# Splitting the later weights during cross-attention, loading them ready, masking self-attention keys by head parity, and accumulating the expert outputs over all experts in PSUM

## The edit

All weights that the third and fourth stages use are packed into one tensor `wall` of 16 parts. In each of the 16 cross-attention batches one part (1280 columns) is loaded, split (high part by ScalarE in two pieces, low part by GpSimd) and stored to DRAM, both parts; the later stages load split weights. The cross-attention output is split before it is stored, and loaded split. The loads of the first weights, of the first tiles of y and of x are issued behind the last scores of cross-attention. In self-attention, y's product (`a1`) runs one tile earlier; the key blocks are gone: keys are masked by the parity of the head only (two copies), and each product takes 32 rows (two heads). In the experts, the hidden layer is multiplied by the gate before it is split, w2 is the stationary operand, and PSUM accumulates over the 8 hidden tiles and all 4 experts; the result is transposed back at the end. The constants are summed by VectorE from w2 and gelu(b1). The hidden layer has a ring of 7 buffers instead of 2.

Cut to its core:

```diff
@@ cross-attention, each batch
+        def load_w(n, index):
+            wait(sp, w_low, n, 1, 0)
+            sp.dma_start(w_raw[:, :], ins["wall"][:, index, :]).then_inc(w_raw_in, 16)
+        def store_w(n, index):
+            wait(sp, w_low, n, 1, 1)
+            sp.dma_start(w_scratch[:, :, index, :].rearrange("q p c -> p q c"), w_split[:, :, :].bitcast(F32)).then_inc(w_out, 16)
...
+                sp.wait_ge(score_out, 32 * B)
+                load_split(sp, W["wout"], w_scratch, WCOLS["wout"][0], W["self_in"][0])
...
+                load_y(sp, W["ysplit"], y_scratch, 0, W["y_in"])
...
+            if ("W", 0) in x:
+                wait(pool, w_high, b, 2, 2)
+                pool.tensor_tensor(w_split[:, 1, :], w_raw[:, :], w_split[:, 0, :].bitcast(F32), ALU.subtract
+                                   ).then_inc(w_low, 1)
...
+                if kind == "W":
...
+                    s = slice(e[1] * WPART // 2, (e[1] + 1) * WPART // 2)
+                    act.activation(w_split[:, 0, s], w_raw[:, s], ACT.Copy).then_inc(w_high, 1)
@@ self-attention
-        for s in range(-2, RT + 4):
-            for name, lag in (("d3n", 4), ("a1", 0), ("d3", 4), ("c1", 2), ("d1", 3), ("b1", 1), ("c1m", 2),
-                              ("a2n", 0), ("b1v", 1), ("a2", 0), ("d2", 3), ("c2", 2), ("b2", 1), ("c3", 2), ("a0", -2)):
+        for s in range(-1, RT + 4):
+            for name, lag in (("d3n", 4), ("a1", -1), ("d3", 4), ("c1", 2), ("d1", 3), ("b1", 1), ("c1m", 2),
+                              ("a2n", 0), ("b1v", 1), ("a2", 0), ("d2", 3), ("c2", 2), ("b2", 1), ("c3", 2)):
...
-            eng.tensor_tensor(kblk[:, z, j, b, :, :], src.unsqueeze(1).to_broadcast([P, 8, L]),
-                              headmask[:, :].unsqueeze(2).to_broadcast([P, 8, L]), ALU.mult).then_inc(done, 1)
...
+                act.activation(qT[:, z, :, :], rows[:, 0:2, :], ACT.Copy).then_inc(S["qT_done"], 1)
+                for u in range(2):
+                    act.activation(kpar[:, z, :, u, :], rows[:, 2:4, :], ACT.Identity, scale=headmask[:, u:u + 1]
+                                   ).then_inc(S["qT_done"], 1)
...
-                        mm = pe.matmul(bank[4 + j][b * L:(b + 1) * L, :], qT[:, z, j, b * L:(b + 1) * L],
-                                       kblk[:, z, j, b, :, :].rearrange("p h s -> p (h s)"), start=True, stop=True)
+                        for g in range(4):
+                            rows = slice(32 * g, 32 * g + 32)
+                            mm = pe.matmul(bank[S_BANK[g]][b * L:(b + 1) * L, j * P:(j + 1) * P], qT[rows, z, j, b * L:(b + 1) * L],
+                                           kpar[rows, z, j, :, b * L:(b + 1) * L], start=True, stop=True)
@@ experts
+        for e in range(1, E4):
+            sp.wait_ge(h_full, 16 * e)
+            load_split(sp, w1, w_scratch, W1_AT[e], w1_in)
+            sp.wait_ge(y_full, 4 * e)
+            sp.wait_ge(c_step, 16 * e)
+            load_split(sp, w2, w_scratch, W2_AT[e], w2_in)
...
+                dve.scalar_tensor_tensor(out=hid[:, m % HRING, :], in0=hid[:, m % HRING, :], scalar=gb[:, e.off, t:t + 1], in1=g,
+                                         op0=ALU.subtract, op1=ALU.mult).then_inc(h_gated, 1)
...
+                dve.scalar_tensor_tensor(out=cacc[:, :], in0=w2[:, t, q, :].bitcast(F32), scalar=gb[:, e.off, t:t + 1],
+                                         in1=cacc[:, :], op0=ALU.mult, op1=ALU.add).then_inc(c_step, 1)
...
-            for r in range(RT + 1):
...
-                for t in range(HT):
-                    mm = split_pair(pe, ybank[r % 3][:, 0:D],
-                                    (lambda q: gbs[:, q, t, :]) if r == 0 else (lambda q: hT[:, t, q, (r - 1) * P:r * P]),
-                                    lambda q: w2[:, t, q, :], t == 0, t == HT - 1)
+        def project(e, half, k):
+            for t in range(HT):
+                if k == 0:
+                    wait(pe, h_done, e, 16, 8 * half + t + 1)
+                mm = split_pair(pe, ybank[half][k][:, :], lambda q: w2[:, t, q, k * P:(k + 1) * P],
+                                lambda q: hT[t][:, q, HALF[half]], e.off == 0 and t == 0, e.off == E4 - 1 and t == HT - 1)
+            mm.then_inc(y_full, 1)
```

More of the change, by code:

```diff
@@ L50 @@
 QK_RING = 4
+WCOLS = {"wout": (0, PAIRS, D), "wqk": (2048, KD, 2 * D), "wvs": (3072, KD, D), "wos": (3584, KD, D)}
+W1_AT, W2_AT = [4096 + 4096 * e for e in range(E4)], [6144 + 4096 * e for e in range(E4)]
+WALL = 4096 + 4096 * E4
+WPART = WALL // B
+HRING = 7
+YRING = 2
+S_BANK = (4, 5, 6, 3)
+HM = 2
+GATE_AT = (6, 7)
 HL3 = ((0, 0), (0, 1), (1, 0))
@@ L81, in plan_x @@
             at += X_UNITS[c]
+            if c in X_AT["W"] and has_a:
+                ev += [("W", X_AT["W"].index(c))]
             if c == X_AT["P3"] and has_b:
@@ L159, with load_y, load_split @@
 assert NUSE % 2 == 0
+def load_y(sp, ysplit, y_scratch, rt, y_in):
+    for q in range(2):
+        sp.dma_start(ysplit[:, rt % YRING, q, :, :, :].bitcast(F32).rearrange("p a b l -> p a (b l)"),
+                     y_scratch[q, :, :, 2 * rt:2 * rt + 2, :].rearrange("p a b l -> p a (b l)")
+                     ).then_inc(y_in[rt % YRING], 16)
+def load_split(sp, to, w_scratch, at, arrived):
+    k, width = to.shape[1], to.shape[3]
+    for q in range(2):
+        sp.dma_start(to[:, :, q, :].bitcast(F32), w_scratch[q].rearrange("p n c -> p (n c)")[:, at:at + k * width]
+                     .rearrange("p (k n) -> p k n", k=k)).then_inc(arrived, 16)
 class Batch:
@@ L440, in block_0 @@
     split_of = [wq, wk, W["wv"]]
+    wspare = wraw[:, 1, :].rearrange("p (r h n) -> p r h n", r=2, h=2)
+    qk_stage = [t[:, r, :, :] for t in (qk_own, wspare) for r in range(2)]
     first = Batch(0)
@@ L809, in half @@
                     wait(act, keys_done, b, 4, g + 1)
+                    if b.turn is None and b.off == 0 and g == 0:
+                        for s in range(QK_RING):
+                            act.wait_ge(F.qk_out[s], 16 * (4 * PAIRS // QK_RING))
                     wait(act, pv_done, b, 26, z - 13)
@@ L1500, in block_3 @@
     y_full = sem("y_full")
-    y_got = sem("y_got")
-    y_add = sem("y_add")
-    c_add = sem("c_add")
-    g_cur = sem("g_cur")
+    y_out = sem("y_out3")
+    c_full, c_done, x2_plus = sem("c_full"), sem("c_done"), sem("x2_plus")
+    f_full = sem("f_full")
     fin_done = sem("fin_done")
     out_done3 = sem("out_done3")
-    def experts(eng, body):
-        body(Batch(0), True)
-        with eng.Fori(0, E4 - 2) as turn:
-            body(Batch(1, turn), True)
-        body(Batch(E4 - 1), False)
+    experts = [Batch(e) for e in range(E4)]
+    HALF = [slice(half * 512, half * 512 + 512) for half in range(2)]
     block = ctx.enter_context(nc.Block())
@@ L1580, in _, with gelu, high @@
-        experts(act, body)
+            act.activation(rT[:, HALF[half]], rT_bank[half][0:E4, :], ACT.Copy).then_inc(rT_out, 1)
+        act.wait_ge(b_in, 48)
+        act.activation(gb[:, :, :], b1[:, :, :], ACT.Gelu).then_inc(gb_done, 1)
+        for e in experts:
+            lag = HRING - 1 if e.off == 0 else 3
+            def gelu(m):
+                z, t = m % HRING, m % HT
+                wait(act, h_full, e, 16, m + 1)
+                wait(act, h_done, e, 16, m + 1 - HRING)
+                act.activation(hid[:, z, :], hbank[m % 2][:, :], ACT.Gelu, bias=b1[:, e.off, t:t + 1]).then_inc(h_gelu, 1)
+            def high(m):
+                half, t = divmod(m, HT)
+                wait(act, h_gated, e, 16, m + 1)
+                act.activation(hT[t][:, 0, HALF[half]], hid[:, m % HRING, :], ACT.Copy).then_inc(h_high, 1)
+            for m in range(2 * HT + lag):
+                if m < 2 * HT:
+                    gelu(m)
+                if e.off == 0 and m == 2:
+                    act.wait_ge(g_max, 1)
+                    act.activation(gate[:, :, :], gate[:, :, :], ACT.Exp).then_inc(g_exp, 1)
+                if e.off == 0 and m == 6:
+                    act.wait_ge(gateT_full, 1)
+                    act.activation(gate_rows[:, :], gate_bank[0:E4 * RT, 0:P], ACT.Copy).then_inc(gateT_out, 1)
+                if m >= lag:
+                    high(m - lag)
@@ L1602, in link @@
             dve.wait_ge(dve_step, chain[0])
-        def rank_of(e):
+        link(dve.tensor_reduce(top[:, :, :], logit[:, :, :], AX.X, ALU.max))
+        dve.tensor_tensor(gate[:, :, :], logit[:, :, :], top[:, :, :].to_broadcast([P, RT, E4]), ALU.subtract
+                          ).then_inc(g_max, 1)
+        for e in range(E4):
             mine = logit[:, :, e:e + 1]
@@ L1670, in _ @@
-        experts(dve, body)
+        link(dve.tensor_scalar(rank[:, :, :], rank[:, :, :], 2.0, None, ALU.is_lt))
+        dve.wait_ge(g_exp, 1)
+        link(dve.tensor_tensor(gate[:, :, :], gate[:, :, :], rank[:, :, :], ALU.mult))
+        link(dve.tensor_reduce(gsum[:, :, :], gate[:, :, :], AX.X, ALU.add))
+        link(dve.reciprocal(gsum[:, :, :], gsum[:, :, :]))
```

(101 more changed lines are left out.)

509 lines of the change are left out of this document (191 added, 318 removed).

## The program it belongs to

```python
x = x + xattn(ctx_1024, layernorm(x), mask)   # 16 batches, 64 rows each, 1601 context rows, 16 heads of 64
x = x + attn(layernorm(x))                    # causal, 16 heads of 16, with rope, 64 rows per batch
x = x + ffn(layernorm(x))                     # 4 experts, top 2, hidden 1024

# attn
scores = einsum('bhtd,bhsd->bhts', q, k)
probs = softmax((scores + mask) / sqrt(16))
out = einsum('bhts,bhsd->bhtd', probs, v)     # then @ W_o.T + b_o

# ffn: every expert is computed for every row
h = gelu(einsum('nd,edh->enh', xf, w1) + b1)
y = einsum('enh,ehd->end', h, w2) + b2
c = einsum('eh,ehd->ed', gelu(b1), w2) + b2
out = einsum('nk,nkd->nd', gates, y_sel - c_sel + c_sum)
```

## Baseline

| | |
|---|---|
| device time, median of 3 runs | 2026.56 us (2021.78 to 2028.35) |
| the profiled execution's own time | 2034.34 us |
| span of its profile | 2032.5 us |
| PE busy | 1900.3 us (93%) |
| DVE busy | 1346.3 us (66%) |
| ACT busy | 947.0 us (47%) |
| POOL busy | 619.8 us (30%) |
| last product of cross-attention ends | about 1623.6 us |
| first product of self-attention begins | 1631.46 us |
| last wait before the experts begins (the router's weight, DMA, 3.61 us) | 1807.70 us |
| PE busy in 1500 to 1600 us (cross-attention) | 98.05 us of 100, granted clock 1.00 |
| PE, DVE, POOL busy in 1700 to 1750 us (self-attention) | 40.10, 40.56, 38.29 us of 50, granted clock 0.90 |
| PE busy in 1850 to 1900 us (experts) | 46.95 us of 50, granted clock 0.97 |

### One profiled run, no edit

The page is one execution under the profiler, slowest core; times in us unless marked ns, Lnnn a source line. Parts: engine busy times, 40 slices in busy tenths (PEclk is TensorE's granted clock), DMA queues, the critical chain, the costliest instruction groups (busy, mean ns, idle before and its releaser), DMA issues. The chain is left out here.

```text
span 2032.5 us, 33329 instructions
## 1 busy us (share of the span) xinstructions
PE 1900.3 (93%) x10868; PEld 1668.3 (82%) x10868; DVE 1346.3 (66%) x3077; ACT 947.0 (47%) x1616; POOL 619.8 (30%) x661
## 2 busy tenths in 40 slices
PE   5889999999999999999999999999999868869998
PEld 4678888888888888888888888888888756648887
DVE  6576767777676767676767767676766358745555
ACT  4545545454545454554545454545454322234443
POOL 3322315050404142332415050404140067611110
PEclk9989999999999999999999999999999978869999
DMA  7620201011111112020201011111101030011100
GB/s 280 229 59 16 51 27 41 26 40 32 34 39 30 41 38 50 15 50 16 50 26 40 26 40 39 30 39 30 52 12 40 5 123 22 1 52 42 43 21 21
DMA packets 111097, 94.94 MB, mean 47 GB/s; under 512 B 70720, under 2 KB 92608, under 8 KB 111040
## 3 DMA queue, kind: packets, MB, share of 16 engines
q1 hardware_dynamic: 111040, 94.19, 16.4%
HBM read 71.11 MB, written 23.07 MB: 46 GB/s over the span
## 5 line engine op out<-in xcount | busy, mean ns | idle before, releaser
L224 PE MATMUL o_bank<-probT,val 128*128 128x512 f32 x2496 | 684.9, 410 | 7.6 <-DVE probT L833 5.0
L224 PE MATMUL s_bank<-keyT,qkT 128*128 128x416 f32 x3072 | 632.3, 355 | 11.5 <-DVE qkT L838 9.7
L224 PEld LDWEIGHTS s_bank<-keyT,qkT 128*128 128x128 f32 x3072 | 570.3, 188 | 44.0 <-issue 11.0
L224 PEld LDWEIGHTS o_bank<-probT,val 128*128 128x128 f32 x2496 | 438.7, 189 | 90.3 <-DVE probT L833 11.6
L798 ACT ACTIVATE prob<-prob,negmax 128x1665 f32<-128x1665 f32 x128 | 216.2, 1689 | 383.1 <-DVE negmax L862 383.1
L833 DVE TENSOR_TENSOR probT<-t_bank,probT 128x512 fp32r<-128x512 f32 x416 | 283.5, 688 | 146.0 <-ACT probT L776 141.2
L776 ACT ACTIVATE probT<-t_bank 128x512 fp32r<-128x512 f32 x416 | 242.8, 591 | 228.5 <-PE t_bank L925 227.3
L857 DVE CUSTOM_DVE_ANT_0 prob<-s_bank,bias 128x416 f32<-128x416 f32 x512 | 296.1, 586 | 67.7 <-PE s_bank L224 66.5
L925 PE MATMUL t_bank<-ident,prob 128*128 128x128 f32 x1664 | 251.3, 274 | 10.6 <-DVE probT L833 6.6
L925 PEld LDWEIGHTS t_bank<-ident,prob 128*128 128x128 f32 x1664 | 205.9, 140 | 52.8 <-DVE probT L833 14.0
L339 POOL TENSOR_TENSOR small<-stats 128x9 f32<-128x9 f32 (+1 forms) x32 | 7.0, 218 | 702.4 <-DVE stats L305 702.4
(11 more groups left out here) (187 smaller groups left out, 1965.3 us busy)
## 6 DMA issues: line engine op xcount, KB each, us to landing
stage<-in_ctx SPq DMA_DIRECT2D x48, 512.0 KB, 3.7
qk_scratch<-qk_stage SPq DMA_DIRECT2D x32, 512.0 KB, 4.0
qk<-qk_scratch SPq DMA_DIRECT2D x16, 1024.0 KB, 6.9
y_scratch<-ystage SPq DMA_DIRECT2D x32, 128.0 KB, 1.7
yraw<-y_scratch SPq DMA_DIRECT2D x8, 512.0 KB, 3.8
stage<-in_w SPq DMA_DIRECT2D x4, 1024.0 KB, 5.0
w2raw<-in_w SPq DMA_DIRECT2D x4, 1024.0 KB, 5.8
mask<-in_mask SPq DMA_DIRECT2D x16, 200.1 KB, 6.8
```

What stands on the lines that cost most here:

```text
L224: mm = pe.matmul(out, weights(a), moving(b), start=first and n == 0, stop=last and n == 2)
```

## Timing with the edit

Run time went down by 0.59%.

The changed kernel takes 2015.16 us (median of 6 runs, 2012.02 to 2016.74) against 2027.45 us for the kernel before (6 runs, 2021.78 to 2029.32): ratio 0.9941, 95% interval 0.9925 to 0.9956. It is faster by 12 us, where 33 us were forecast, and lies 1.2 us above the range.

The account below looks back on a forecast made before the run. TensorE was taken to bound each stage to a different degree, 98% busy in cross-attention and idle at handovers elsewhere. Self-attention -29, experts -11 and cross-attention +5 gave -35 us, rounded to -33 us: 1994 us, range 1976 to 2014 us.

Parts of the forecast that it names:

- Cross-attention, forecast +5 us: Cross-attention: added ScalarE and GpSimd work and the split y mostly fit in idle time; 0.3 us a batch, 5 us in all.
- the way to the other side: Cross-attention: weight split holds back VectorE and TensorE 3.3 us in each of 16 batches, giving 2040 us; slower: chance 0.06.
- Self-attention, forecast -26 us with the router's weight load: Self-attention up to the router's products: -22 us from waits inside the stage and -3.6 us from the router's load, -25.6 us.
- the router's weight load: Start of the experts: the load of the router's weights, 3.6 us, goes; the prediction counted it with the experts.
- TensorE's wait for normalised rows: Self-attention: 16 us of this 23.0 us wait go, through y's earlier product and less VectorE and GpSimd work.
- counted as even: Self-attention: score products become more and narrower, with no gain or loss claimed.
- The idle time between the stages: Between cross-attention and self-attention: TensorE's 7.9 us stand for weights and y to be split shrinks by 7 us.
- Experts, forecast -7 us without the router's weight load: Experts: the -11 us forecast for the stage, less the router's 3.6 us load counted elsewhere, -7.4 us.
- The ninth product of each expert: Experts: the ninth product goes, saving 12.0 us.
- The +7.2 us for fewer but wider products with w2: Experts: 768 products of 90.5 us become 384 of the hidden ones' width, which take 97.7 us: +7.2 us.

## Review

### Why the prediction missed

The forecast was 1994 us, 33 us faster; measured were 2015.16 us, 12 us faster. (Its terms add up to -35 us, which it put down as -33 us.) The direction was right. The main cause of the shortfall is one term: work placed on GpSimd and ScalarE during cross-attention was counted as nearly free, and its place in the schedule made it cost some 30 us.

- **Cross-attention, forecast +5 us, measured +27.7 us in the profiles: the step that failed.** The forecast said that the weight split mostly fits in idle time of ScalarE and GpSimd, and allowed 0.3 us a batch. GpSimd was indeed idle two thirds of the time. But its 2.9 us subtraction began about 1.2 us ahead of VectorE's normalisation of the softmax weights, for which TensorE waits: 1.09 us became 2.59 us. ScalarE's copy likewise came just ahead of a copy that TensorE needed. Together this made a batch of 94.9 us one of 96.8 us. Between 100 and 1560 us TensorE waited for the normalisation 15 times, once at the start, as before, and 14 times for 1.12 us; these waits rose from 4.0 to 22.8 us, and those for the transposed weights that come behind ScalarE's copy from 5.0 to 13.4 us, 27.2 us more together. With ScalarE's second piece, and so GpSimd's subtraction behind it, placed two chunks later in the batch and all work kept, the kernel took 1983.97 us, 31 us less, and cross-attention ended when it did before the change. With the subtraction cut to 8 of 1280 columns it took 1987.79 us, and with it cut into five instructions in place 1990.79 us. The forecast named this very collision as the way to the other side, at 3.3 us a batch, and then gave it a small chance and left it out of the sum; the trace of before could have priced it, since the same normalisation already showed durations of 1.09 and 2.85 us there, the longer one begun 0.4 us behind a GpSimd product of 2.39 us. The Trainium skill, SBUF — State Buffer, section SBUF: two separate sides, says that VectorE (in an instruction of a two-port mode or with two SBUF inputs) and GpSimd share a port pair that the instruction which starts first holds to its end, while the other is fully blocked. By that rule the loss depends on the length of a single instruction and on which starts first, not on the sum of work; the traces agree, as the five short instructions, 69.1 us of work in all, left the normalisation at 1305 ns. Which mode the normalisation runs in, no view here states.
- **Self-attention, forecast -26 us with the router's weight load, measured -26.5 us: the right number by luck.** The forecast took 16 us from TensorE's wait for normalised rows, by the earlier product of y. That wait only fell from 23.0 to 19.1 us, and with y's product put back a tile later the kernel took 2010.19 us, no more than with it. VectorE made the rows behind its score work in either case; with the rows made ahead of it the wait fell to 1.5 us, and the kernel took 2010.47 us. What was gained lay elsewhere. The score products, which the forecast counted as even, fell from 18.7 to 6.0 us of TensorE: with the key blocks back in full, products included, the kernel took 2026.83 us, 11.7 us more (15.3 us in the stretch). A swap of two loops that the forecast did not price is worth 5 to 7 us: alone, in the kernel before, it gave 2020.43 us against 2027.42 us, and taken back in the changed kernel it cost 6.1 us of the stretch. The wait ahead of the router's first product fell by 3.5 us, as forecast (3.6 us). These three make 25 us.
- **The idle time between the stages, forecast -7 us, measured 7.9 to 3.2 us.** Right in kind; TensorE still stands 3.2 us where self-attention begins.
- **Experts, forecast -7 us without the router's weight load, measured -19.8 us in the profiles.** The ninth product of each expert, for its constant (12.0 us in all), went as forecast. The +7.2 us for fewer but wider products with w2 was wrong: it took the hidden products' 97.7 us as their normal pace, though that sum held stretches of 7.3 to 8.4 us for 24 products behind each stop. At full pace 96 products of 512 columns take 22.3 us, no more than the 192 narrow ones did (22.8 us), and the hidden products themselves fell from 97.7 to 90.7 us. And a stop that went could give back more than its own length: with a stop of 2.84 us put back in three experts the kernel took 12.2 us more, 8.5 us for the stops and 3.8 us for slower products behind them, nearly all of it behind the first two.

The too small cost of cross-attention outweighed the gain in the experts that was taken too low. Not settled is the balance inside self-attention: the profile with y's product a tile later was 3.7 us shorter in that stretch, and if that is a cost of the earlier product and not scatter (the same code took 150.8 to 155.3 us), some 5 us of gain have no named source. That y is no longer split by GpSimd in that stage (14.4 us of its time before) is a candidate that was not tested alone.

### What to carry to other kernels

Before work is put on an engine with idle time, look up what the critical engine's supplier does in those microseconds: here a GpSimd instruction of 2.9 us that had begun 1.2 us earlier made a VectorE instruction 1.5 us longer in nearly every batch. Place such work behind the short critical instruction, or cut it into short ones. Read the time of a group of products at full pace, free of the stretches behind a stop; otherwise the gain of removing the stop is read too low. Where products use only half the weight columns, let neighbours write different halves of the output.

### What the runs showed of the hardware that was not expected

- GpSimd's subtraction of 128x1280 took 2.9 us where it began first and 3.5 us where it was the one to wait; cut in five, in its old place, it left VectorE's normalisation at 1305 ns on average (1303 ns with the subtraction moved away).
- 256 score instructions of 32 rows, 64 weight columns and 128 moving columns kept TensorE busy 6.0 us, and 5.9 us when all products of one row group came in a row: the order of the row groups made no difference. In the second order neighbours alternated between the halves of the output partitions.
- 256 instructions with 64 weight columns and 32 moving ones took 20.3 us with their outputs on one half of the partitions in turn for 8 pairs, and 12.0 us alternating between the halves; in the changed kernel it was 17.5 and 11.5 us.
- A stop of 2.84 us was followed by products at 7.34, 7.06 and 5.75 us for what takes 5.44 us at full pace; the granted clock in the 7 us from the restart was 0.76, 0.80 and 1.00.
